# A residual added by two engines: GpSimd one row of four, VectorE three

**Trace summary.** The page is one execution under the profiler, slowest core; times in us unless marked ns, Lnnn a source line. Parts: engine busy times, 40 slices in busy tenths (PEclk is TensorE's granted clock), DMA queues, the critical chain, the costliest instruction groups (busy, mean ns, idle before and its releaser), DMA issues.

```text
span 13786.3 us, 239034 instructions
## 1 busy us (share of the span) xinstructions
PE 11903.4 (86%) x63847; PEld 4285.1 (31%) x63847; DVE 11918.7 (86%) x14833; ACT 4261.8 (31%) x10849; POOL 11726.1 (85%) x6536
## 2 busy tenths in 40 slices
PE   6888988889888898888988889888898888989888
PEld 2332323323233232332323333233332333323333
DVE  7888898888988889888898888988889888888888
ACT  2332423324233242332423324233242332413323
POOL 6897988979888798887988879888798887988889
PEclk9998989999899999999989999899998999989999
DMA  3241422414224142241422314223142231412313
GB/s 67 58 109 48 111 55 59 108 48 111 54 64 103 48 112 53 65 100 50 115 49 70 96 50 113 50 70 96 50 112 50 74 92 51 114 47 77 90 53 85
DMA packets 1188828, 1043.57 MB, mean 76 GB/s; under 512 B 345010, under 2 KB 1088818, under 8 KB 1187378
## 3 DMA queue, kind: packets, MB, share of 16 engines
q1 hardware_dynamic: 1187378, 1026.78, 29.2%
HBM read 400.39 MB, written 471.86 MB: 63 GB/s over the span
## 4 chain that ended last, share of the span: by engine, by line
issue 42%; PE 32%; POOL 12%; DVE 10%; POOLq 1%; ACT 1%; DVEq 1%; DMA 0%; SPq 0%; ACTq 0%
POOL prod L445 12%; PE acc L883 11%; PE acc L953 10%; PE spread L904 7%; DVE prod L793 4%; DVE img_a L738 2%; PE p_chain L857 2%; DVE acc L793 2%; DVE spread L793 1%; POOLq L442 1%; PE p_chain L863 1%; PE p_norm L872 1%; DVE prod L712 1%; PE acc L921 0%; DMA img_b<-result 0%
## 5 line engine op out<-in xcount | busy, mean ns | idle before, releaser
L445 POOL TENSOR_TENSOR prod<-prod 128x768 f32<-128x768 f32 x6144 | 11357.7, 1851 | 2021.7 <-DVE prod L793 830.7
L793 DVE SCALAR_TENSOR_TENSOR prod<-img_a,cf,spread 128x768 f32<-128x768 f32 x5760 | 5612.4, 1009 | 491.0 <-PE spread L904 426.8
L904 PE MATMUL spread<-filters,wcopy 54*128 54x384 bf16 x20736 | 3582.8, 348 | 1031.9 <-DVE prod L793 721.7
L883 PE MATMUL acc<-prod,ident 128*128 128x384 f32 x9216 | 4314.0, 552 | 182.5 <-POOL prod L430 112.4
L793 DVE SCALAR_TENSOR_TENSOR prod<-img_b,cf,spread 128x768 f32<-128x768 f32 x3072 | 3010.6, 1010 | 513.2 <-PE spread L904 464.4
L953 PE MATMUL acc<-img_b,wconv 128*64 128x384 f32 (+1 forms) x19200 | 3018.4, 522 | 412.9 <-DVE img_a L738 334.5
L904 PEld LDWEIGHTS spread<-filters,wcopy 54*128 54x128 bf16 x20736 | 981.3, 93 | 5869.3 <-DVE prod L793 3069.8
L883 PEld LDWEIGHTS acc<-prod,ident 128*128 128x128 f32 x9216 | 1410.7, 192 | 1047.1 <-issue 740.5
L953 PEld LDWEIGHTS acc<-img_b,wconv 128*64 128x64 f32 (+1 forms) x19200 | 946.2, 142 | 1412.0 <-issue 1351.7
L485 ACT ACTIVATE parts<-p_norm 128x192 bf16<-128x192 f32 x1152 | 380.4, 330 | 3088.7 <-PE p_norm L867 3088.7
L480 ACT ACTIVATE parts<-p_norm 128x192 bf16<-128x192 f32 x1152 | 380.4, 330 | 2390.7 <-DVE p_norm L641 2386.4
(11 more groups left out here) (70 smaller groups left out, 5417.6 us busy)
## 6 DMA issues: line engine op xcount, KB each, us to landing
parts_dram<-parts SPq DMA_DIRECT2D x1152, 144.0 KB, 1.8
img_b<-result SPq DMA_DIRECT2D x1536, 96.0 KB, 2.2
y_dram<-img_a SPq DMA_DIRECT2D x384, 384.0 KB, 2.7
kept<-y_dram SPq DMA_DIRECT2D x384, 384.0 KB, 3.3
result_dram<-result SPq DMA_DIRECT2D x768, 192.0 KB, 2.7
img_a<-in_x SPq DMA_DIRECT2D x330, 384.0 KB, 5.4
filters<-parts_dram SPq DMA_DIRECT2D x2304, 40.5 KB
img_a<-in_x SPq DMA_DIRECT2D x30, 432.0 KB, 5.4
```

Source lines behind the costliest of these rows:

```text
L445: nc.gpsimd.tensor_tensor(out=total, in0=total, in1=prod[:, (SLOTS if ddf else SLOTS_0)[tap], :], op=ALU.add).then_inc(sum_step, 1)
L793: nc.vector.scalar_tensor_tensor(out=dst, in0=rows(source[ddf], i * ROWS + tap // 3, ROWS, tap % 3), scalar=cf[:, min(ddf, 1), tap:tap + 1 ...
L883: return nc.tensor.matmul(psum_rows(acc, 2 * chunk, 2), lhsT=ident[:], rhs=flat(prod[:, slot, chunk * CHUNK:(chunk + 1) * CHUNK]), start=F ...
L904: mm = nc.tensor.matmul(psum_rows(spread[(par + tap) % 2], 2 * chunk, 2), lhsT=wcopy[c, tap, :], rhs=flat(filters[c, par, :]), start=True, ...
```

**Starting point.**

| what | value |
|---|---|
| time, median of 3 (lowest, highest) | 13816.12 us (13793.36, 13836.18) |
| time of the profiled execution | 13788.06 us |
| its span | 13786.3 us |
| VectorE busy | 11918.7 us, 86% |
| TensorE matmul busy | 11903.4 us, 86% |
| GpSimd busy | 11726.1 us, 85% |
| ScalarE busy | 4261.8 us, 31% |
| mean granted TensorE clock | 0.925 of full speed |

**Task.**

```python
def _ddf_pack(x, sw, sb, sstd, cw1, cb1, cw2, cb2, cstd):
    s = jnp.einsum('bchw,oc->bohw', x, sw) + sb[None, :, None, None]
    s = _filter_norm_spatial(s, sstd)            # over the nine taps of a pixel
    g = x.mean(axis=(2, 3))
    cf = jax.nn.relu(g @ cw1.T + cb1) @ cw2.T + cb2
    cf = _filter_norm_channel(cf, cstd, B, C)
    patches = jnp.stack([xp[:, :, i:i + H, j:j + W] for i in range(3) for j in range(3)], axis=2)
    return jnp.einsum('bckhw,bck,bkhw->bchw', patches, cf, s)

x = x + conv3x3(leaky_relu(_ddf_pack(x, ...), 0.1)) + bc     # layer 1, then its convolution
out = relu(_ddf_pack(x, ...))                                # layer 2
out = _ddf_pack(out, ...)                                    # layer 3
return x + out
```

**Patch.** GpSimd adds one row (192 columns) of the residual instead of two. VectorE adds the other three rows (576 columns) onto the sixth product, in its buffer, after the product of tap 6 of the same tile and before GpSimd adds that product. The two identity matmuls of TensorE on `kept` are gone. The semaphore that they raised, which lets the next fetch into `kept` start, is raised by VectorE's addition, and GpSimd's fifth addition waits for it too.

```diff
@@ SyncE, fetch of the residual
                     sp.wait_ge(sum_step, added(im, 2, i - 2) + ADDS[2])
-                    sp.wait_ge(residual_added, im * TILES + i - 1 + PRIMED)
+                    sp.wait_ge(three_added, im * TILES + i - 1 + PRIMED)
                     sp.dma_start(kept[:, i % 2, :], ...).then_inc(kept_in[i % 2], 16)
@@ GpSimd, add_residual
-                nc.gpsimd.tensor_tensor(out=prod[:, par, 0:CHUNK], in0=prod[:, par, 0:CHUNK],
-                                        in1=kept[:, par, 0:CHUNK], op=ALU.add).then_inc(sum_step, 1)
+                nc.gpsimd.tensor_tensor(out=prod[:, par, 0:W], in0=prod[:, par, 0:W],
+                                        in1=kept[:, par, 0:W], op=ALU.add).then_inc(sum_step, 1)
@@ GpSimd, step
+                    if ddf == 2 and tap == 5:
+                        pool.wait_ge(three_added, im * TILES + i + 1 + PRIMED)
@@ VectorE, step, after the product of each tap
+                            if ddf == 2 and tap == 6:
+                                dve.wait_ge(product_ready, n * TAPS + 5 + 1 + PRIMED)
+                                dve.wait_ge(kept_in[par], (im * (TILES // 2) + i // 2 + 1) * 16)
+                                nc.vector.tensor_tensor(out=prod[:, SLOTS[5], W:TILE], in0=prod[:, SLOTS[5], W:TILE],
+                                                        in1=kept[:, par, W:TILE], op=ALU.add).then_inc(three_added, 1)
@@ TensorE, accumulate
                 if tap == 4:
                     add(SLOTS[7], 1)
-                    if ddf == 2:
-                        pe.wait_ge(kept_in[par], (im * (TILES // 2) + i // 2 + 1) * 16)
-                        nc.tensor.matmul(psum_rows(acc, 2, 2), lhsT=ident[:], rhs=flat(kept[:, par, CHUNK:TILE]),
-                                         start=False, stop=False, skip_group_check=True).then_inc(residual_added, 1)
```

More of the change, by code:

```diff
@@ L199, in ddf_stack_kernel @@
         acc_ready = sem("acc_ready")
-        residual_added = sem("residual_added")
+        three_added = sem("three_added")
         pair_ready = sem("pair_ready")
@@ L271, in _ @@
         def _(sp):
-            for primed in (normed_ready, product_ready, tile_done, leaky_done, low_ready, conv_stored, residual_added, x_in,
+            for primed in (normed_ready, product_ready, tile_done, leaky_done, low_ready, conv_stored, three_added, x_in,
                            pair_ready, *stored, *paired):
@@ L387, in image_body @@
                 for i in range(2):
-                    sp.wait_ge(residual_added, im * TILES + PRIMED)
+                    sp.wait_ge(three_added, im * TILES + PRIMED)
                     sp.dma_start(kept[:, i, :], y_dram[:, i * TILE:(i + 1) * TILE]).then_inc(kept_in[i], 16)
```

**After the run.** Slower: a run takes 1.4% more time than it did.

The changed kernel takes 14009.07 us (median of 4, 14005.93 to 14020.83) against 13818.09 us before: 1.0141 times the time, with a 95% interval of 1.0123 to 1.0159, or 191 us more. The page of the kernel after: its span, the busy time of the engines, the granted TensorE clock in 40 slices, the chain of work that ended last, and three groups of instructions (busy us, mean ns | idle before, with what ended it).

What follows compares the result with a forecast made beforehand. GpSimd was taken to bound the third layer: saving 0.41 us and losing 0.5 to 0.75 per tile, net about 0.28 us slower, times 384 tiles about 110 us, giving 13925 us, range 13790 to 14050.

Steps and rivals of the forecast that it cites:

- GpSimd sets the third layer's tile of 10.42 us: Third layer: five additions (9.39 us) and the half-tile residual (0.99 us) fill 10.38 of GpSimd's 10.42 us per tile.
- GpSimd's saving: Third-layer residual add on GpSimd, 192 columns instead of 384: about 0.58 us instead of 0.99, 0.41 us less per tile.
- the two engines shut each other out: Third layer: VectorE's add with two SBUF inputs (about 0.71 us) and GpSimd's additions contend, as in the first layer.
- the leaky step: First-layer VectorE instruction reading SBUF alone, 0.951 us, at worst 2.534; two GpSimd additions lose 0.69 us while it runs.
- GpSimd's loss: Third layer: GpSimd loses 0.5 to 0.75 us per tile to VectorE's new addition.
- The 0.28 us per tile: Third layer: net slowdown per tile, from a range of 0.1 to 0.35 us; over 384 tiles about 110 us.
- TensorE is not the bound: Third layer: TensorE's two lost matmuls only let the spread filters that VectorE waits for (0.59 and 0.81 us) come sooner.
- VectorE's wait for GpSimd's running addition: Third layer: this wait fits roughly into the idle time that VectorE has.
- The way to the other side: Third layer: additions hardly exclude each other, VectorE sets 10.25 us, 65 us gained, 13750 us; faster by over 0.3%: chance 0.13.
- VectorE's busy time of 9.5 us per tile: Third layer, faster case: VectorE at about 9.5 us busy plus 0.71 for the new addition sets a 10.25 us tile.

**Why the prediction was right in time and half right in cause.**

The main cause of the 191 us: VectorE's new addition reads two inputs from SBUF and so excludes GpSimd's additions, and is excluded by them. Given one input from PSUM instead, the changed kernel took 13703.45 us (ratio to before 0.9948) and not 14009.07 (1.0141). About half of that cost came through TensorE's clock: with the second input still in SBUF, and TensorE's wait behind the addition filled with matmuls that serve no result, it took 13838.85 us (1.0040).

That GpSimd sets the third layer's tile of 10.42 us was right: without the exclusion the tile shrank to 10.02 us, 9.40 for five additions and 0.59 for the shorter residual.

GpSimd's saving, forecast as 0.41 us per tile, was right: the residual add fell from 0.99 to 0.59 us.

That the two engines shut each other out, read from a VectorE instruction of the first layer with two SBUF inputs (the leaky step), was right and decisive: the new addition takes 747 ns with one SBUF input and 1375 ns in the mean with two. The Trainium skill's "SBUF — State Buffer", section "Who interferes with whom", states that a VectorE instruction with two SBUF inputs contends with a GpSimd one that reads SBUF, and that one with a single SBUF input outside the two-port modes doesn't. Both halves agree with these two durations.

GpSimd's loss was mis-sized: 0.5 to 0.75 us per tile were forecast, 0.41 was measured (five additions from 9.39 to 9.80 us). The prediction took them from 0.69 us that two of GpSimd's additions lose beside the leaky step. That figure counts the usual gap between two additions as a loss, about 0.08 us (five additions take 9.39 us, five medians make 9.08), and belongs to 768 columns; without the gap, and for 576 columns, an estimate from the same rows is 0.46 us. In an undisturbed tile, saving and loss cancel, and it takes 10.42 us as before. The 0.28 us per tile, from which the forecast of 13925 us came, therefore doesn't exist where the prediction put it. That the measured time lies in its range of 13790 to 14050 us is in part luck: of the 1.4% by which the time grew, 1.0% came by way of TensorE's clock, which the sum doesn't have.

The step that failed is that TensorE is not the bound, so that its two lost matmuls only let the spreads come sooner. VectorE's wait for GpSimd's running addition does fit into VectorE's idle time, as was said (10.24 us busy of 10.42), but it is handed on to TensorE: it stood still for 1.48 us in each tile, and some tiles later its granted clock fell to the lower level. Then TensorE was the bound, for 11.88 us with 11.69 busy, and the next tile took 11.83 us as well. 146 of 368 tile intervals took more than 11 us, 24 before, and about 198 of the 218 us lost between the tiles lie in them. It isn't the lost matmuls alone: taken out of the kernel before, without the new addition, they left the time at 0.9981 of it, with the clock held. Nor do they help when put back in their old place: matmuls of the same shape with zero weights, beside the excluding addition, made the kernel 1.0466 times as long, since they stand in TensorE's queue ahead of a spread that VectorE needs, so that VectorE's addition meets GpSimd's at a worse moment (2.37 us in place of 1.56 in the tiles shown). A tile takes 11.88 us with them and the exclusion, 10.26 us with them and without the exclusion.

The way to the other side was that the additions hardly shut each other out, GpSimd falls to 10.0 us per tile, VectorE sets 10.25 us, and 66 us are gained (13750 us). It was the right one: with the exclusion taken away the kernel took 0.9948 of the time before, a gain of about 72 us, and GpSimd set a tile of 10.02 us. In its terms VectorE's busy time of 9.5 us per tile without the addition was too large: the tile of before shows 8.92 us at full clock, so GpSimd and not VectorE set the tile. Of the 0.40 us per tile that this gave, part went at the layer's ends, where more tiles took over 11 us (52 of 368, 24 before).

What stays open is what exactly tips the clock. In the changed kernel several tiles in a row, each with the same wait of 1.48 us, kept it, and then one lost it; the kernel before without its two matmuls, whose longest wait in such tiles was 1.2 us, kept it in all of them between the ends of a layer. Whether the matmuls put into the wait held it by shortening the wait to 0.81 us or by making up the work of the two lost ones (TensorE's busy time per tile rose from 8.87 to 9.51 us, 9.59 before the change) isn't separated, so the lost matmuls may have a part in the drop once the wait is there. In the kernel with zero-weight matmuls the clock fell with TensorE busy for 9.53 us per tile, but its tiles are longer and its wait is 2.29 us, and whether work with zero weights counts for the clock as other work does, no run shows.

**What to carry to other kernels.**

Before moving an elementwise add from TensorE or GpSimd to VectorE, look where its inputs lie: two from SBUF beside a busy GpSimd cost both engines, and the same add with one input from PSUM costs only its own time (747 ns here). The kernel that showed this leaves three rows of the residual out, so it prices the exclusion and is no finished way round it. Then follow the longer wait to the engine behind it, and read the tiles' lengths one by one beside the granted clock, since a mean of 11.1 us (4097 us over 368) here hid tiles of 10.4 and of 11.9. If a wait on TensorE can't be avoided, spare matmuls in the wait itself can be worth their place (1.0141 to 1.0040 of the time before), while the same kind of work ahead of something that is waited for made it worse (1.0466).

**What the runs showed of the hardware.**

- TensorE's clock fell although it was busy for 8.87 of 10.43 us and never waited longer than 1.49 us in the tiles just before; it came back within one tile of nearly unbroken work (11.69 of 11.88 us busy).
- The drop shown costs two tiles: 1.46 us in the slow one and 1.41 us in the next at full clock, in which GpSimd waits 1.37 us for its first product.
- The exclusion is not symmetric in time: per tile it costs GpSimd 0.41 us and VectorE 0.8 us (1.56 against 0.75). In the tile shown VectorE's addition starts 0.95 us before the end of a running addition of GpSimd and ends 0.6 us after it; where GpSimd stood idle, in the slow tile, it took 0.75 us.
